# Feature interaction on 8 cores: gathers paced by their own sending, and 28 batches of interactions in place of 30

**Profiler page.** How to read it: one execution, slowest core, us unless ns; L and a number is a source line. 1 busy time by engine, 2 the same in 40 slices (tenths; PEclk the granted TensorE clock), 3 DMA queues, 4 the chain that set the end, 5 groups by cost and what they waited for, 6 DMA issues and landing times.

```text
span 116.0 us, 3367 instructions; the slowest of 8 cores (113.7 to 116.0 us)
## 1 busy us (share of the span) xinstructions
PE 103.1 (89%) x1283; PEld 59.4 (51%) x1283; DVE 83.9 (72%) x95; ACT 56.5 (49%) x66; POOL 68.0 (59%) x83
## 2 busy tenths in 40 slices
PE   4929797779689899999999998999999999998693
PEld 4916432445244455544555454456554555447491
DVE  2399784499219699379999929998999599933411
ACT  4392294999969999399999710001000100021212
POOL 0098998999889898988999898894000000000000
PEclk9995999999999999999999999999999999999999
DMA  1989960087810498002970003900000000000000
GB/s 13 225 245 287 326 229 7 6 192 182 336 21 9 112 269 311 17 11 70 321 272 15 17 8 69 210 11 11 6 3 6 0 0 0 0 6 0 0 6 0
DMA packets 5537, 11.11 MB, mean 96 GB/s; under 512 B 1905, under 2 KB 2962, under 8 KB 5394
## 3 DMA queue, kind: packets, MB, share of 16 engines
q1 hardware_dynamic: 4098, 10.21, 29.4%
q0 software_dynamic: 1280, 0.66, 3.7%
q10 hardware_dynamic: 144, 0.03, 0.1%
HBM read 10.89 MB, written 0.00 MB: 94 GB/s over the span
## 4 chain that ended last, share of the span: by engine, by line
PE 75%; issue 9%; ACT 6%; DMA 6%; DVE 1%; SPq 0%; ACTq 0%; DVEq 0%
PE t_ps L463 27%; PE h_ps L477 21%; PE plain_ps L431 19%; DMA hot_tbl<-hot_tables_dram 6%; ACT hot_ones L324 5%; PE t_ps L547 2%; PE t_ps L515 1%; PE plain_ps L443 1%; PE t_ps L508 1%; PE plain_ps L547 1%; PE h_ps L547 1%; ACT x_cols L315 1%; PE t_ps L533 1%; PE plain_ps L525 1%; DVE hot_ones L396 0%
## 5 line engine op out<-in xcount | busy, mean ns | idle before, releaser
L383 DVE TENSOR_TENSOR prod<-t_ps,x_cols 128x1024 f32<-128x1024 f32 (+3 forms) x60 | 61.9, 1085 | 17.5 <-PE t_ps L463 14.0
L291 POOL DMA_INDIRECT x_rows<-tbl_dram,idx x40 | 40.7, 1017 | 11.3 <-POOL pace L290 6.3
L463 PE MATMUL t_ps<-x_cols,w 32*128 32x256 f32 x420 | 40.3, 405 | 1.7 <-issue 0.9
L463 PEld LDWEIGHTS t_ps<-x_cols,w 32*128 32x128 f32 x420 | 24.9, 183 | 16.5 <-issue 16.0
L431 PE MATMUL plain_ps<-hot_ones,hot_tbl 128*32 128x256 f32 x336 | 24.5, 406 | 5.8 <-DMA hot_tbl<-hot_tables_dram 2.1
L477 PE MATMUL h_ps<-prod,dw 128*16 128x256 f32 x420 | 29.3, 382 | 0.0
L290 POOL MEMSET pace<- 128x640 uint16 x39 | 27.2, 697 | 0.0
L328 ACT ACTIVATE hot_ones<-hot_ones,one 128x1024 f32<-128x1024 f32 x22 | 25.3, 1152 | 2.0
L324 ACT ACTIVATE hot_ones<-hot_ids,idx 128x1024 f32<-128x1024 uint16 x22 | 25.1, 1139 | 1.8 <-DMA idx<-ids_in_dram 1.8
L367 DVE TENSOR_SCALAR hot_ones<-hot_ids,idx 128x1024 f32<-128x1024 uint16 x20 | 19.2, 1010 | 3.0 <-DMA idx<-ids_in_dram 3.0
L431 PEld LDWEIGHTS plain_ps<-hot_ones,hot_tbl 128*32 128x32 f32 x336 | 12.4, 116 | 15.4 <-issue 11.1
(11 more groups left out here) (43 smaller groups left out, 23.3 us busy)
## 6 DMA issues: line engine op xcount, KB each, us to landing
hot_tbl<-hot_tables_dram SPq DMA_DIRECT2D x4, 512.0 KB
hot_ids<-hot_ids_dram SPq DMA_DIRECT2D x5, 256.0 KB, 5.1
w<-w_dram SPq DMA_DIRECT2D x1, 1216.0 KB
w<-w_dram SPq DMA_DIRECT2D x1, 832.0 KB
x_rows<-tbl_dram,idx POOLq DMA_INDIRECT x40
hot_tbl<-hot_tables_dram SPq DMA_DIRECT2D x1, 640.0 KB
dw<-dw_dram SPq DMA_DIRECT2D x1, 592.0 KB
w<-w_dram SPq DMA_DIRECT2D x1, 576.0 KB
```

The lines of the kernel that those rows point to most:

```text
L291: pool.indirect_dma_start(x_rows[:, n, t, E * c:E * c + E], None, dram[f"tbl_{ORDER[CF * J + c]}"], bass.IndirectOffsetOnAxis(ap=idx[:, at ...
L383: nc.vector.tensor_tensor(prod[:, o % PROD_RING, 0:n, :], slots_of(o), xj, ALU.mult).then_inc(s_prod, 1)
L463: last = nc.tensor.matmul(t_ps[:, o % T_RING, r % 2, slot, :], w[rows, W_BLOCK0[J] + I, :], x_cols[rows, I, :], start=True, stop=True, til ...
```

**Timings so far.**

| | before |
|---|---|
| time, median of 3 runs (lowest to highest) | 119.1 us (117.8 to 126.27) |
| profiled execution: its own time / span of the slowest core | 117.58 / 116.0 us |
| spans of the 8 cores | 113.7 to 116.0 us |
| PE busy | 103.1 us (89%) |
| DVE busy | 83.9 us (72%) |
| ACT busy | 56.5 us (49%), 22 one-hot blocks of two activations (1139 and 1152 ns) |
| GpSimd busy | 68.0 us (59%): 40 gathers of 1017 ns mean, 39 memsets of 697 ns mean |
| DVE one-hot blocks | 20, 19.2 us |
| PE busy in 20.0 to 25.6 / 25.6 to 30.8 / 30.8 to 41.0 us | 3.92 / 5.18 / 7.85 us |
| PE busy in 41 to 58 / 58 to 78 / 78 to 102 us | 16.93 / 19.70 / 24.00 us |
| DVE busy in 78 to 102 us | 22.01 us |

**Computes.**

```python
e = jnp.stack([tbl_0[ids[:, 0]], ..., tbl_39[ids[:, 39]]], axis=1)      # (2048, 40, 32) f32
# the layer on e: all 780 pairs i < j of the 40 fields, W (780, 32, 32)
xi, xj = x[:, idx_i, :], x[:, idx_j, :]
t = jnp.einsum('bpe,pef->bpf', xi, W)
p = jnp.einsum('bpf,bpf->bp', t, xj)
h = p @ dense_w + dense_b                                               # (2048, 16)
out = (h - mu) * jax.lax.rsqrt(var + LN_EPS) * gamma + beta
...
h = jnp.concatenate([z, dense_ctx], axis=1)
h = relu(h @ W_top1 + b_top1); h = relu(h @ W_top2 + b_top2); y = h @ W_top3
```

**Patch.** Three things. GpSimd's memset between two gathers goes; a gather now waits on a semaphore that the one ahead raises when the engine has sent it. The batches of an even chunk no longer end in one that holds the chunk alone with itself: chunk 2 with itself is held back and shares a batch with chunk 4 with itself, and chunk 6 with itself one with chunk 8. The batches are 28, and the multiply of a shared one takes two column blocks of `x_cols` at a stride, two units at a time. With them, the tables of order are set anew: VectorE makes seven of the eight blocks of chunk 1 (six before) ahead of its first multiply, and four of chunk 3 (three before); ScalarE makes 20 blocks (22 before), and its copies stand elsewhere among them.

```diff
-BATCHES = [(J, Is) for J in range(CHUNKS) for Is in [(I, I + 1) if I < J else (I,) for I in range(0, J + 1, 2)]]
-OPS = [(J, [(r, I) for r in rs for I in Is if CF * I + r < CF * J + CF - 1]) for J, Is in BATCHES for rs in ((0, 1), (2, 3))]
+ALONE_WITH = {0: None, 2: None, 4: 2, 6: None, 8: 6}
+BATCHES = [((0, 0),)]
+for _J in range(1, CHUNKS):
+    _slots = [(I, _J) for I in range(_J + 1)]
+    if _J % 2 == 0:
+        _slots.pop()
+        if ALONE_WITH[_J] is not None:
+            _slots += [(ALONE_WITH[_J], ALONE_WITH[_J]), (_J, _J)]
+    BATCHES += [tuple(_slots[n:n + 2]) for n in range(0, len(_slots), 2)]
+OPS = [[(r, I, J) for r in rs for I, J in slots if CF * I + r < CF * J + CF - 1] for slots in BATCHES for rs in ((0, 1), (2, 3))]
...
 DVE_BEFORE = {
     (0, 0): 0, (0, 1): 0, (0, 2): 0, (0, 3): 0, (0, 4): 0, (0, 5): 0,
-    (1, 0): 0, (1, 1): 0, (1, 2): 0, (1, 4): 2, (1, 5): 2, (1, 6): 2,
-    (3, 0): 4, (3, 2): 4, (3, 4): 4,
-    (5, 0): 12, (5, 4): 13,
-    (7, 0): 23, (7, 3): 25, (7, 6): 27,
+    (1, 0): 0, (1, 1): 0, (1, 2): 0, (1, 3): 0, (1, 4): 0, (1, 5): 0, (1, 6): 0,
+    (3, 0): 4, (3, 1): 4, (3, 2): 4, (3, 3): 4,
+    (5, 0): 10, (5, 4): 11,
+    (7, 0): 21, (7, 3): 23, (7, 6): 25,
 }
...
-_COPY_AFTER = [2, 4, 6, 9, 12, 15, 18, 22, 22, 22]
+_COPY_AFTER = [2, 3, 7, 9, 13, 15, 18, 20, 20, 20]
...
                         if at:
 
-                            if at > 1:
-                                pool.wait_ge(s_pace, at - 1)
-                            nc.gpsimd.memset(pace[:, :], 1).then_inc(s_pace, 1)
+                            pool.wait_ge(s_sent, at)
                         pool.indirect_dma_start(
                             x_rows[:, n, t, E * c:E * c + E], None, dram[f"tbl_{ORDER[CF * J + c]}"],
-                            bass.IndirectOffsetOnAxis(ap=idx[:, at:at + 1], axis=0),
+                            bass.IndirectOffsetOnAxis(ap=idx[:, at:at + 1], axis=0), engine_sem=s_sent,
                         ).then_inc(s_x[J], 16)
...
-                xj = x_cols[:, J, :].rearrange("p (u b) -> p u b", u=1).to_broadcast([P, n, NB])
-                nc.vector.tensor_tensor(prod[:, o % PROD_RING, 0:n, :], slots_of(o), xj, ALU.mult).then_inc(s_prod, 1)
+                if units[0][2] == J:
+                    xj = x_cols[:, J, :].rearrange("p (u b) -> p u b", u=1).to_broadcast([P, n, NB])
+                    nc.vector.tensor_tensor(prod[:, o % PROD_RING, 0:n, :], slots_of(o), xj, ALU.mult).then_inc(s_prod, 1)
+                    continue
+
+                other = units[0][2]
+                for u in range(0, n, 2):
+                    last = nc.vector.tensor_tensor(prod[:, o % PROD_RING, u:u + 2, :], slots_of(o)[:, u:u + 2, :],
+                                                   x_cols[:, other:J + 1:J - other, :], ALU.mult)
+                last.then_inc(s_prod, 1)
...
-                if J in Is:
-                    pe.wait_ge(s_cols, J + 1)
+                pe.wait_ge(s_cols, newest + 1)
```

More of the change, by code:

```diff
@@ L32 @@
 CHUNKS = FIELDS // CF
-BATCHES = [(J, Is) for J in range(CHUNKS) for Is in [(I, I + 1) if I < J else (I,) for I in range(0, J + 1, 2)]]
-OPS = [(J, [(r, I) for r in rs for I in Is if CF * I + r < CF * J + CF - 1]) for J, Is in BATCHES for rs in ((0, 1), (2, 3))]
+ALONE_WITH = {0: None, 2: None, 4: 2, 6: None, 8: 6}
[8 more added lines that the diff above has]
+OPS = [[(r, I, J) for r in rs for I, J in slots if CF * I + r < CF * J + CF - 1] for slots in BATCHES for rs in ((0, 1), (2, 3))]
 NO, N_BATCH = len(OPS), len(BATCHES)
-FIRST_BATCH = [min(b for b in range(N_BATCH) if BATCHES[b][0] == J) for J in range(CHUNKS)]
-UNIT0 = [sum(len(us) for _, us in OPS[:o]) for o in range(NO)]
-NU = sum(len(us) for _, us in OPS)
+FIRST_BATCH = [min(b for b in range(N_BATCH) if BATCHES[b][-1][1] == J) for J in range(CHUNKS)]
+UNIT0 = [sum(len(us) for us in OPS[:o]) for o in range(NO)]
+NU = sum(len(us) for us in OPS)
 W_BLOCK0 = [J * (J + 1) // 2 for J in range(CHUNKS + 1)]
@@ L43, in tile_of @@
 def tile_of(o, n):
-    return (n + len(OPS[o - 1][1]) * (o % 2)) % CF
-TILE_UNITS = [[UNIT0[o] + n for o in range(NO) for n in range(len(OPS[o][1])) if tile_of(o, n) == tile]
+    return (n + len(OPS[o - 1]) * (o % 2)) % CF
+TILE_UNITS = [[UNIT0[o] + n for o in range(NO) for n in range(len(OPS[o])) if tile_of(o, n) == tile]
               for tile in range(CF)]
@@ L108 @@
             PIECES[_first + _k * _count // HOT_K[_J]].append(('pick', ONES.index((_J, _k))))
-PACE = 640
 WARM_START, WARM_STATS, WARM_NORM = 22, 4, 3
@@ L140, in dlrm_tower @@
         hot_ids = sb("hot_ids", [P, len(HOT_CHUNKS), CF * NB], U16)
-        pace = sb("pace", [P, PACE], U16)
         hot_tbl = sb("hot_tbl", [P, TBL_BLOCKS, E])
@@ L186, in dlrm_tower @@
         s_one = sem("s_one")
-        s_pace = sem("s_pace")
+        s_sent = sem("s_sent")
         s_picked = sem("s_picked")
@@ L227, in slots_of @@
         def slots_of(o):
-            n = len(OPS[o][1])
-            if len(BATCHES[o // 2][1]) == 1:
+            n = len(OPS[o])
+            if len(BATCHES[o // 2]) == 1:
                 return t_ps[:, o % T_RING, 0:n, 0, :]
@@ L371, in _ @@
             dve.wait_ge(s_ids, 16)
-            for o, (J, units) in enumerate(OPS):
-                n = len(units)
+            for o, units in enumerate(OPS):
+                n, J = len(units), units[-1][2]
                 for block, before in DVE_BEFORE.items():
@@ L447, in interact @@
             def interact(b):
-                J, Is = BATCHES[b]
+                slots = BATCHES[b]
+                J, newest = slots[-1][1], max(I for I, _ in slots)
                 pair = (2 * b, 2 * b + 1)
@@ L452, in interact @@
                         pe.wait_ge(s_w[n], 16)
-                if J in Is:
-                    pe.wait_ge(s_cols, J + 1)
-                for slot, I in enumerate(Is):
+                pe.wait_ge(s_cols, newest + 1)
+                for slot, of in enumerate(slots):
                     for o in pair:
@@ L459, in interact @@
                             pe.wait_ge(s_prod, o + 1 - T_RING)
-                        mine = [r for r, of in OPS[o][1] if of == I]
-                        for r in mine:
+                        for r in [r for r, I, J_of in OPS[o] if (I, J_of) == of]:
                             rows = slice(E * r, E * r + E)
-                            last = nc.tensor.matmul(t_ps[:, o % T_RING, r % 2, slot, :], w[rows, W_BLOCK0[J] + I, :],
-                                                    x_cols[rows, I, :], start=True, stop=True, tile_position=(E * r, 0))
-                        if slot == len(Is) - 1:
+                            last = nc.tensor.matmul(t_ps[:, o % T_RING, r % 2, slot, :], w[rows, W_BLOCK0[of[1]] + of[0], :],
+                                                    x_cols[rows, of[0], :], start=True, stop=True, tile_position=(E * r, 0))
+                        if slot == len(slots) - 1:
                             last.then_inc(s_t, 1)
@@ L474, in reduce @@
                         pe.wait_ge(s_dw[part], 16)
-                for n in range(len(OPS[o][1])):
+                for n in range(len(OPS[o])):
                     u, tile = UNIT0[o] + n, tile_of(o, n)
@@ L580 @@
     dw_units = np.zeros((CF, NU, D), np.float32)
-    for o, (J, units) in enumerate(OPS):
-        for n, (r, I) in enumerate(units):
+    for o, units in enumerate(OPS):
+        for n, (r, I, J) in enumerate(units):
             for c in range(CF):
```

**Effect.** Run time went up by 4.4%.

The kernel after takes 123.54 us, median of 10 runs (121.52 to 125.51), against 118.27 us before (10 runs). The ratio is 1.044, 95% interval 1.035 to 1.052: slower.

The account below looks back on a forecast made before the run. ScalarE's copies of finished chunks were to set the pace until 41 us, then a nearly full TensorE. From about 117.8 us, 2.5 us for copies and 1.3 us for clock, less 0.4 us for gathers and merging, gave 121.2 us, range 118.4 to 123.8.

Parts of the forecast that it names:

- the gathers are off the path: Before 41 us ScalarE's copies set the pace; TensorE waited only 0.4 us for gathers, the most that dropping memsets could gain.
- both terms of the sum: Late copies of ScalarE before 41 us, 2.5 us lost; TensorE's clock falling after longer stands, 1.3 us on average.
- The picks for chunk 5 start 2.5 us later: At TensorE, behind ScalarE's late copy of chunk 4: the picks start at 43.4 us, not 40.88, 2.5 us lost.
- The two longer stands may bring the half clock back: TensorE's waits for the copies of chunks 2 and 4 may lower its clock to 0.50: 0 to 3 us.
- The saved and the fuller batches sum to zero: On TensorE, losing chunk 6's lone 0.7 us batch and gains of 0.5 us (chunk 4) and 0.8 us (chunk 8) net zero.

**Why the prediction was right.**

The prediction was that the kernel would be slower, 121.2 us in a range to 123.8, because two of ScalarE's copies come behind four one-hot blocks each, TensorE stands for them, and its clock falls. It measured 123.54 us, ratio 1.044. The direction, the late copies and the half clock held. One step failed, that the gathers are off the path, and both terms of the sum had the wrong size: the late copies cost less than forecast and the clock more.

**The main cause.** The copies of chunks 2 and 4 stand too late in ScalarE's order. ScalarE makes four blocks of two activations between the copies of chunks 1 and 2, and four between those of 3 and 4. On the slowest core the copies come at 16.70 and 26.11 us, 9.41 us apart, and at 32.19 and 41.73 us, 9.54 us apart; 0.28 + 4 x 2.29 = 9.4 us was forecast. TensorE finished its batches early and stood 2.75 and 3.14 us for them, where stands of about 5 and 4 us were forecast, and did its next work at half clock. With only the list of the copies' places changed, and batches, gathers and blocks kept, the kernel took 117.53 us in place of 123.54 us, a gain of 5.2% of the time before. With the tables of before put back, and the 28 batches and the new pacing of the gathers kept, it took 118.51 us.

**The picks for chunk 5 start 2.5 us later.** The number held by luck. The copy of chunk 4, which they wait for, comes 2.6 us later in the median of the eight cores (41.7 against 39.1 us). But two errors cancel in it. The forecast had 23.7 us from the copy of chunk 1 to that of chunk 4 and a start 1 us earlier than before. With matmuls of ones filling TensorE's stands that distance is 23.7 us (20.1 before), so ScalarE's order was counted right; but the start is 2.5 us earlier, so the copies alone cost 1.1 us (40.2 against 39.1), not 2.5. The other 1.5 us is the half clock, which the forecast had as a term by itself: after the first stand the eight picks for chunk 3 took 4.9 to 5.7 us on seven cores, and 3.66 us on the core at full clock, so the copy of chunk 3 came late.

**The gathers are off this path, and dropping the memsets is worth at most 0.4 us.** This step failed, twice. TensorE's wait for gathered rows was to vanish; it grew, from 0.4 to 2.15 us on the slowest cores, because chunk 1 was done sooner, and after it the clock of the slowest core fell for the first time (0.67 from 20 to 23 us). And the step looked only at who waits for gathered rows. The memsets, 39 on GpSimd, also slowed VectorE: its one-hot blocks took 890 ns in the median beside them and 749 ns with the memsets taken out and nothing else changed. The forecast priced 13 such blocks at 1.00 us; they took 9.05 us together, 0.70 us each, and the copy of chunk 1 came at 16.7 us, not 19.1. With the gathers' new pacing alone the kernel took 116.85 us, ratio 0.986: a gain of about 1.6 us, which the rest of the change threw away. By the Trainium skill, page "SBUF — State Buffer", section "Who interferes with whom", VectorE's `tensor_scalar` can take a mode that needs the port pair it shares with GpSimd, and the engine that comes second waits until the first has finished. The trace agrees as far as it goes: the blocks vary from 732 to 1630 ns with memsets, but from 733 to 980 ns without, and the longest memset took 1132 ns where the median one took 645. Which engine held the port is not in the trace.

**The two longer stands may bring the half clock back, 0 to 3 us, 1.3 us on average.** The mechanism held and the size was too small. On the slowest core the eight picks for chunk 3, behind the first of these stands, took 5.35 us (3.66 at full clock). Around the second TensorE was busy for 1.21 of the 3 us from 38 us on; the granted clock was 0.58 and 0.50 in the next two stretches of 3 us, and the first three picks for chunk 5, 24 matmul instructions, took 2.79 us that took 1.50 us before. The mean clock of the cores was 0.93 to 0.985, where it was 0.97 to 1.00. With matmuls of ones put into these two stands and into the one of 2.15 us ahead of the gathered rows of chunk 2, and the copies of chunks 1 and 2 as late as in the kernel after, it took 121.03 us, ratio 1.013: what the filling gave back of the clock is 3.6 us by the middle values (1.2 to 6.1 us by the intervals). That is over the forecast's 1.3 us and, at the middle value, over its 3 us at most; three of the eight cores still fell to half clock, so it is not all that the clock cost. The Trainium skill, "TensorE: Matmul & The Clock Gate", section "HAM oscillation — how this bites in real kernels", tells of a kernel in which each wait for data makes the next tile's work start at half rate; here three waits of the slowest core, 2.15, 2.75 and 3.14 us, were each followed by work at half clock. The length of the stand alone does not decide it: on core 3 of the same execution TensorE stood 3.14 us before the same three picks, and they took 1.50 us. On core 2 it stood 2.31 us, they took 1.50 us as well, and that core's span was 115.4 us, against 121.4 us. What sets these cores apart is not shown.

**The saved and the fuller batches sum to zero.** Held for the second half: from the copy of chunk 6 to the copy of the sum h it takes 47.5 us in both kernels. Without chunk 6 by itself, the stretch from the copy of chunk 6 to that of chunk 7 is 0.8 us shorter (11.5 against 12.3), and what follows is 0.9 us longer (36.1 against 35.3). It did not hold for the first half. From the copy of chunk 4 to that of chunk 5 the shared batch costs 0.4 us where nothing else disturbs (8.52 against 8.11 us), where 0.5 us was forecast. But with the tables of before, the 28 batches cost 0.020 over the kernel with the gathers alone, about 2.4 us. The forecast left out what the lone batch of chunk 2 was good for: it filled TensorE's wait between the picks for chunk 3. Without it four of the eight cores stood there twice, up to 1.64 us each time and mostly for ScalarE's blocks, and fell to half clock; with the gathers alone no core's clock fell there. How much of the 2.4 us that is, no run separates. On three of these cores TensorE also stood 0.5 to 1.2 us inside a group of matmuls, whose cause no view shows.

**The sum.** Forecast: 2.5 us for the copies, 1.3 us for the clock, 0.4 us gained, 3.4 us in all. Measured, in parts of the time before (118 us): 0.014 gained by the gathers, 0.020 lost by the batches, 0.037 by the tables, together 0.043. The forecast missed the gain at VectorE and what the held-back batch costs, and had too little for the clock and too much for the copies; these errors cancel in part, and it landed 2.3 us low.

**What to carry to other kernels.**

Where an engine alternates between making inputs and handing on a result, its order is a schedule: count what stands between two hand-overs, times the length of one, before batches are moved, because a batch that is held back is work that no longer hides the wait. Price a wait of TensorE by more than its length: here three waits of 2 to 3 us cost some 3.6 us more through the clock, on some cores and not on others. And instructions that only pass time need not be free: measure the instructions of the neighbouring engines with and without them. Here VectorE's blocks took 749 ns in place of 890.

**What the runs showed of the hardware.**

One might expect the gathers to run much closer together once the memsets are gone. They did not. The semaphore that an indirect DMA of GpSimd raises when it is sent let the next one start 0.77 us after the engine's own span had ended, and the distance from one gather's start to the next, mostly 1.76 to 2.02 us before (0.95 to 1.20 us of gather, 0.65 us of memset, 0.17 us of waiting), became mostly 1.72 to 1.98 us; on average it fell from 1.88 to 1.77 us. GpSimd on core 0 after:

```profile
12.64 1.22 POOL L294 DMA_INDIRECT x_rows<-tbl_dram,idx  x1 [0.77 <-DMA x_rows<-tbl_dram,idx]
14.63 0.95 POOL L294 DMA_INDIRECT x_rows<-tbl_dram,idx  x1 [0.77 <-DMA x_rows<-tbl_dram,idx]
16.35 0.95 POOL L294 DMA_INDIRECT x_rows<-tbl_dram,idx  x1 [0.77 <-DMA x_rows<-tbl_dram,idx]
```

The last gather starts at 74.1 us (78.8 us before). With the copies earlier this is the next limit: TensorE then waited 2.7 to 5.8 us in all for gathered rows, by core.
